# A head's Q, K and second K copy loaded and waited for chunk by chunk; scatter rows spread out; new static orders

## What was changed

A head's K is loaded as four chunks and the compressed columns (C) apart, so a head has thirteen pieces, Q, K, KW and C. Each has its own moment from which it may be issued (`step_after`), which is when the head two before it has used its place, and belongs to a group with a semaphore of its own (`piece_group`); a step waits for its groups alone. The order of the pieces differs between a head that goes up and one that goes down. In GpSimd's order the letters x, which were neighbours across the window's edge, stand fifteen items apart. The orders of all five engines are new strings; a window of ACT now starts a step later and one of SP at other items. The semaphores named `landed` are shared by all stages.

```diff
     return 1 if v == UNITS_B - 1 else v % SLOTS
-PIECES_H = 12
+EVEN_HEAD = [("Q", 0), ("Q", 1), ("Q", 2), ("Q", 3), ("W", 0), ("W", 1), ("C", 0), ("K", 0), ("K", 1), ("K", 2), ("K", 3), ("W", 2),
+             ("W", 3)]
+ODD_HEAD = [("Q", 3), ("K", 3), ("W", 3), ("Q", 2), ("K", 2), ("W", 2), ("Q", 1), ("K", 1), ("W", 1), ("Q", 0), ("K", 0), ("C", 0),
+            ("W", 0)]
 LOAD_COPIES = 2
+def rises(s):
+    return s % BODY < NC
+def step_after(s, t, k):
+    last = {"Q": k, "C": NC - 1, "K": NC - 1, "W": min(k + 1, NC - 1)}[t] if rises(s) else {"C": NC - 1}.get(t, NC - 1 - k)
+    return s - 2 * NC + last + 1
+def piece_group(rising, t, k):
+    if rising:
+        return "W%d" % k if t == "W" else "R%d" % k
+    if t == "W":
+        return "W%d" % min(k + 1, NC - 1)
+    return "R%d" % (k if t == "Q" else NC - 1)
+GROUP_SIZES = {up: collections.Counter(piece_group(up, t, k) for t, k in order) for up, order in ((True, EVEN_HEAD), (False, ODD_HEAD))}
 def items_of(eng, letter, s):
...
             "POOL x": [("rows", s)] + [("scatter", s, t) for t in range(2)] if s % BODY == 0 else [],
             "SP g": [("augdma", s, k) for k in copies], "SP t": [("store", s)],
             "SP q": [("qload", s, k) for k in range(0, copies_of(c), LOAD_COPIES)],
-            "SP h": [("hload", s, n) for n in range(PIECES_H)] if s % NC == 0 else []}[eng + " " + letter]
+            "SP h": [("hload", s, t, k) for t, k in (EVEN_HEAD if rises(s) else ODD_HEAD)] if s % NC == 0 else []}[eng + " " + letter]
 ORDER = {
-    "PE": ("ruuuvrruruurrrguururrvurrurruurrvkruruurrururuvrrugururvrurkuuruvrurururruuruvrrruuurrvurugruukuvrru"
-            "urururvrrvrurrururukururruuruvrgruuurvurrguuurvkkruururuguvrrruurururruvurrurvkruururruugvurrurruruu"
-            "rgvrurukrurururruvrr",
+    "PE": ("ruuurruruvrrururugrvurururuurrkurvuurrruuvrrugruruuvrurruruurvrukruuurrrvrurururururrvruurugrvruurru"
+            "ruururvkrururruuvgruruukrurrurvruururvkurugururvrruukrurruugurvrrruururvurgkuuurrvrruururururruvrruu"
+            "urgvrurururuurkrvurr",
             {"r": (3, 5), "u": (0, 0), "v": (-1, 0), "g": (2, 0), "k": (4, 0)}),
-    "ACT": ("eeeseeegeeeeseeekeeeeeesgeeeeekeeeeeeeeseeeeegkeeeeeeeseeeekeeeeegeeeegeeekkeeeegeseeeeeeekeeeeegees"
-            "eeegeekeeees",
-            {"e": (0, 0), "s": (-1, 0), "g": (2, 0), "k": (4, 0)}),
-    "DVE": ("rrrrrrrmrrrrrrrrrfrrrrrrrrcrrrrmrrrrrrrfrrrcrrrrmcrrrrrmrrfrrrrrrrrrcfrrmrrrrfrccrrmrrrrrrrfmrrrrrcr"
-            "rfrrrrrrmrrrrrrrcrrf",
-            {"r": (3, 5), "m": (3, 0), "f": (3, 0), "c": (4, 0)}),
-    "POOL": ("xxmafcmafcmchamfhacfmafccmafmafcmacfx",
-            {"x": (0, 0), "m": (3, 0), "a": (3, 0), "f": (3, 0), "c": (4, 0), "h": (4, 0)}),
-    "SP": ("hhhhhhthhhhhhgggtgtqqqggggtqqqggqqtqqgggggghhhhhhhhhhhhggggqggggqttggqgqtgqgqg",
-            {"h": (4, 0), "t": (-2, 0), "g": (2, 0), "q": (3, 0)}),
+    "ACT": ("egeeeeeseekeeeeesegeeeeeeeekeeeeeseeeeegeeeeeeekeeeegeekseeeeeekeegeeekeeegeeseeeegkeeeeeeeeeseeegee"
+            "eekeeseeeees",
+            {"e": (1, 0), "g": (2, 0), "s": (0, 0), "k": (4, 0)}),
+    "DVE": ("rrrrrrrrmrrrrrrrcfrrrrrmrrrrrrrrrcrrrrrrrfrrrrrmrrrrrrrfrcrrrmrrrcrrrfmrrrrcrrfrrmrrrcrfrrrmrrrrrcrr"
+            "rrfrrrrrrmrrrrrrcrrf",
+            {"r": (3, 5), "m": (3, 0), "c": (4, 0), "f": (3, 0)}),
+    "POOL": ("cmacfmafcmhafcxxmacfmacfmacfmxahcfmaf",
+            {"c": (3, 0), "m": (3, 0), "a": (3, 0), "f": (3, 0), "h": (4, 0), "x": (0, 0)}),
+    "SP": ("tggqgqqhhgtghghhhthhhqqtgghhhgqghqthhhhqggggtqqtqhggggghghhtqqgggghhhghqggqqgghg",
+            {"t": (-6, 0), "g": (-2, 0), "q": (-2, 1), "h": (0, 11)}),
 }
...
         assert N // P == 2 * (BH // 2)
         const_in = sem("b_const_in")
         filled = sem("b_filled")
-        kq_in = [sem(f"b_kq_in{i}") for i in range(2)]
+        piece_in = [{g: sem(f"b_in{i}_{g}") for g in GROUP_SIZES[i == 0]} for i in range(2)]
         qx_in = [sem(f"b_qx_in{i}") for i in range(4)]
         aug_in = [[sem(f"b_aug_in{i}_{n}") for n in range(3)] for i in range(4)]
         vh_ok = sem("b_vh_ok")
...
         def loads_through(w, r):
             f = lambda c: len(range(0, copies_of(c), LOAD_COPIES))
             return w * (16 * (f(SEQ[r % 4]) + f(SEQ[r % 4 + 4]))) + 16 * through_fourth(r, f)
+        def pieces_through(w, r, g):
+            return (w + r // BODY + 1) * (16 * GROUP_SIZES[rises(r)][g])
         def augs_through(w, r, n):
             f = lambda c: set_sizes(c)[n]
...
             run(BH // 2 - 1, cut(name, BH // 2 - 1))
             run(BH // 2, cut(name, BH // 2))
-        landed = {e: sem(f"b_landed_{e}") for e in "PDTS"}
+        landed = d["landed"]
         blk = ctx.enter_context(nc.Block())
         @blk.sync
         def _(sp):
-            def head_load(w, r, n):
+            def head_load(w, r, t, k):
                 p, head = r // NC % 2, w * HEADS_W + r // NC
-                t, k = divmod(n, PIECES_H // 3)
-                dst, src = (Q[p], K[p], KW[p])[t], d["qp_d" if t == 0 else "kp_d"][bass.ds(head, 1), :, :].rearrange("o r t -> r o t")
-                lo, hi = k * CH, TK if t == 1 and k == NC - 1 else (k + 1) * CH
-                if n == 0:
-                    wait(sp, s_full, units_before(w, r - NC))
-                    land(sp, landed["S"])
-                sp.dma_start(dst[0:QK, lo:hi].unsqueeze(1), src[:, :, lo:hi]).then_inc(kq_in[p], 16)
+                dst = {"Q": Q, "K": K, "C": K, "W": KW}[t][p]
+                src = d["qp_d" if t == "Q" else "kp_d"][bass.ds(head, 1), :, :].rearrange("o r t -> r o t")
+                lo, hi = (T, TK) if t == "C" else (k * CH, (k + 1) * CH)
+                n = step_after(r, t, k)
+                wait(sp, s_full, units_before(w, n - 1) + 1 if t == "Q" else units_before(w, n))
+                land(sp, landed["S"])
+                sp.dma_start(dst[0:QK, lo:hi].unsqueeze(1), src[:, :, lo:hi]).then_inc(piece_in[p][piece_group(rises(r), t, k)], 16)
             def step_load(w, r, k):
...
                     wait(pe, {"A": scs_ok, "G": stage_ok, "D": reduced}[who], holder_count(w, who, v))
                 c, p, par = chunk_of(s), s // NC % 2, s % 2
                 q0 = c * CH
-                if s % NC == 0 and (kind == "scs" or kind == "loc" and r == 0):
-                    pe.wait_ge(kq_in[p], (w + s // BODY + 1) * LOADS)
+                if kind == "scs" or kind == "loc" and r == 0:
+                    pe.wait_ge(piece_in[p]["R%d" % c], pieces_through(w, s, "R%d" % c))
                 if kind == "scs":
                     ov = out[:, :].rearrange("p (t n) -> p t n", t=4)
                     pe.matmul(ov[:, :, 32 * c:32 * c + 32], ident[:, :], (cmp_m if c else cmp_m0)[:, :, :], start=True, stop=False,
...
             def scores(w, s, u):
-                c, p, m, v = chunk_of(s), s // NC % 2, s % 4, before(s, units_of) + u
+                c, p, m, v = chunk_of(s), s // NC % 2, s % 4, (before(s, units_of) + u) % UNITS_B
                 unit = units_before(w, s) + u
                 wait(pe, exp_ok, unit - (1 if v in (1, UNITS_B - 1) else 2))
                 if u == 0:
...
                 if u in first_units(c):
                     n = first_units(c)[u]
                     pe.wait_ge(aug_in[m][n], augs_through(w, s, n))
+                if u == 1 and "W%d" % c in piece_in[p]:
+                    pe.wait_ge(piece_in[p]["W%d" % c], pieces_through(w, s, "W%d" % c))
                 out, segs = S[slot_of(v)], banks_of(c)[u]
                 if segs[0][0] == "L":
                     i = pe.matmul(out[:, :], ident[:, :], win_mT[:, 0:CH], start=True, stop=False, skip_group_check=True)
...
             "slot": sb("slot", [P, TT, 2], I32),
             "scat": sb("scat", [P, TT, 2], I32),
         }
+        d["landed"] = {e: ctx.enter_context(nc.semaphore(f"landed_{e}")) for e in "PDTS"}
         with nc.sbuf_tensor("V", [P, BH, TP, D], F32) as V:
             big["V"] = V
             phase_a(nc, d, big)
```

More of the change, by code:

```diff
@@ L19 @@
+import collections
 from contextlib import ExitStack
@@ L412, in put_v @@
             return copy(dst, src[:, :].rearrange("p (t h e) -> p t h e", t=2, h=H))
-        landed = {e: sem(f"a_landed_{e}") for e in "PDT"}
+        landed = d["landed"]
         blk = ctx.enter_context(nc.Block())
@@ L739, in phase_r @@
         tab_zero = sem("r_tab_zero")
-        landed = {e: sem(f"r_landed_{e}") for e in "PDT"}
+        landed = d["landed"]
         blk = ctx.enter_context(nc.Block())
@@ L925, in phase_b @@
         consts_total = 16 * (len(consts) + 4)
-        LOADS = PIECES_H * 16
         HEADS_W = 2
@@ L1024, in run @@
                     if it[0] == "hload":
-                        head_load(w, it[1], it[2])
+                        head_load(w, *it[1:])
                     elif it[0] == "qload":
@@ L1181, in exponential @@
             def exponential(w, s, u):
-                c, v = chunk_of(s), before(s, units_of) + u
+                c, v = chunk_of(s), (before(s, units_of) + u) % UNITS_B
```

(4 more changed lines are left out.)

## The program it belongs to

```python
k_c = k_pad.reshape(B, H, nb, G * D) @ Wck                   # B=4, H=16, T=2048, D=16, blocks of G=16 keys
s_b = jnp.einsum('bhtd,bhnd->bhtn', q, k_c) / scale
out_c = softmax(where(c_ok, s_b, NEG)) @ v_c                 # compressed branch
_, top_idx = jax.lax.top_k(logits_c, 4)                      # the 4 best blocks of each query
out_s = softmax(q . k of those blocks, causal) @ v           # selected branch
out_l = softmax(q . k, at most 32 back) @ v                  # local branch
out = gates[..., 0:1] * merge(out_c) + gates[..., 1:2] * merge(out_s) + gates[..., 2:3] * merge(out_l)
...
x = x + out @ Wo + ffn(xn)                                   # ffn: router, top 2 of 8 experts, capacity
```

## Where the time went without the edit

| | |
|---|---|
| median of 3 runs | 4314.47 us (4312.63 to 4319.37) |
| profiled execution | 4304.87 us, span 4303.0 us |
| mean granted TensorE clock | 0.933 of full speed |
| busy: PE, DVE, ACT, POOL | 3772.2 (88%), 2593.9 (60%), 2283.3 (53%), 1497.8 (35%) us |
| PE in 700 us of the loop (1420 to 2120 us) | 638.96 us, clock 0.96 |
| DVE in the same 700 us | 567.61 us |

### Profiler output for the unedited kernel

One profiled execution on the slowest core, in us unless ns is written; L12 is line 12 of the kernel. 1 busy time (PEld: TensorE's weight loads), 2 busy tenths in 40 slices (PEclk: granted clock), 3 DMA queues, 4 the chain that ended last, 5 costly groups with the idle time before them and its releaser, 6 DMA issues. The chain is left out here.

```text
span 4303.0 us, 96676 instructions
## 1 busy us (share of the span) xinstructions
PE 3772.2 (88%) x24596; PEld 2145.5 (50%) x24916; DVE 2593.9 (60%) x7568; ACT 2283.3 (53%) x4381; POOL 1497.8 (35%) x3256
## 2 busy tenths in 40 slices
PE   8999358998998998998999999988959999999943
PEld 6666124444444444444444444444436666666632
DVE  3333756887887887887887888877722222222233
ACT  2222146777877777777877777777821122112200
POOL 2222133444444444444444444434411111111056
PEclk9889588999999999999999999999979999999976
DMA  5454294444444443444444443344455454444466
GB/s 169 157 166 156 62 61 115 121 115 109 123 121 109 115 122 106 116 123 110 119 120 114 113 124 108 112 112 108 110 130 157 144 152 139 146 149 146 138 200 206
DMA packets 505303, 551.45 MB, mean 128 GB/s; under 512 B 109008, under 2 KB 400912, under 8 KB 505040
## 3 DMA queue, kind: packets, MB, share of 16 engines
q1 hardware_dynamic: 488464, 514.66, 44.1%
q0 software_dynamic: 16576, 34.17, 3.0%
HBM read 329.20 MB, written 187.92 MB: 120 GB/s over the span
## 5 line engine op out<-in xcount | busy, mean ns | idle before, releaser
L1191 ACT ACTIVATE b_pr<-b_scores 128x512 f32<-128x512 f32 (+1 forms) x2816 | 1495.6, 593 | 286.3 <-PE b_scores L1120 169.7
L1239 DVE TENSOR_REDUCE b_bm<-b_ring 128x32 f32<-128x512 f32 (+3 forms) x2560 | 1424.0, 604 | 207.3 <-PE b_ring L1080 180.2
L1080 PE MATMUL b_ring<-b_k,b_q 96*128 96x512 bf16 (+3 forms) x2560 | 836.1, 361 | 144.7 <-DVE b_bm L1239 121.1
L1141 PE MATMUL b_acc_sel<-b_pr,b_vh 128*32 128x512 f32 (+3 forms) x5120 | 763.3, 557 | 0.0
L1120 PE MATMUL b_scores<-b_qx,b_k 128*128 128x512 bf16 (+3 forms) x2336 | 707.8, 353 | 4.0 <-ACT b_pr L1191 2.0
L1612 ACT ACTIVATE c_hT<-c_bank,c_b 128x512 f32<-128x512 f32 x256 | 175.9, 687 | 726.1 <-PE c_bank L1581 726.1
L1320 POOL TENSOR_SCALAR b_aug<-b_rep 128x192 bf16<-128x192 f32 (+3 forms) x256 | 364.1, 1422 | 390.4 <-DVE b_rep L1263 381.4
L1080 PEld LDWEIGHTS b_ring<-b_k,b_q 96*128 96x128 bf16 x2560 | 230.1, 98 | 536.8 <-DVE b_bm L1239 307.4
L1581 PE MATMUL c_bank<-c_xT,c_w 128*128 128x512 f32 x1024 | 450.2, 598 | 9.4 <-DVE c_xT L1620 9.3
L1591 PE MATMUL c_bank<-c_w,c_hT 128*128 128x256 f32 x2048 | 450.6, 381 | 0.0
L1591 PEld LDWEIGHTS c_bank<-c_w,c_hT 128*128 128x128 f32 x2048 | 387.2, 190 | 55.1
(11 more groups left out here) (174 smaller groups left out, 4901.9 us busy)
## 6 DMA issues: line engine op xcount, KB each, us to landing
b_qx<-qp_d SPq DMA_DIRECT2D x448, 192.0 KB, 3.1
accS_d<-b_accS_s SPq DMA_DIRECT2D x192, 256.0 KB
accB_d<-b_accB_s SPq DMA_DIRECT2D x256, 128.0 KB
b_qx<-b_stage SPq DMA_DIRECT2D x960, 32.0 KB, 1.8
c_ac<-accS_d SPq DMA_DIRECT2D x104, 256.0 KB
qp_d<-a_qpart SPq DMA_DIRECT2D x192, 128.0 KB
kp_d<-a_kpart SPq DMA_DIRECT2D x192, 128.0 KB
b_q<-qp_d SPq DMA_DIRECT2D x256, 96.0 KB, 2.0
```

Source lines behind the costliest of these rows:

```text
L1080: i = pe.matmul(out[:, 0:n], Q[p][0:QK, q0 + r * P:q0 + (r + 1) * P], K[p][0:QK, kk * CH:kk * CH + n], start=True, stop=not edge)
L1141: i = pe.matmul(out, VH[p][:, j, :], pr, start=value_starts(c)[g, kind, j, q], stop=False, tile_position=(0, col), skip_group_check=True)
L1191: act.activation(PR[gpar][:, at:at + wd], S[slot_of(v)][:, 0:wd], ACT.Exp).then_inc(exp_ok, 1)
L1239: dve.tensor_reduce(bm[par][:, r, 32 * kk:32 * kk + n // G], out[:, 0:n].rearrange("p (n g) -> p n g", g=G), AX.X, ALU.max).then_inc(reduc ...
```

## A guess before measuring

TensorE was taken to bound the attention loop; of at most 8.8 us lost a window, 5 us x 30 windows = 150 us would go, giving 4165 us, between 4080 and 4285 us, with chance 0.87 for faster.

## Timing with the edit

Faster: a run takes 3.6% less time than it did.

The kernel after the change took 4161.47 us (median of 4 runs, 4154.86 to 4162.52), against 4314.62 us before: a ratio of 0.9641, 95% interval 0.9629 to 0.9653, or 153 us less. The profiled execution took 4162.52 us (span 4160.7 us), with a mean granted clock of 0.947 where it was 0.933.

A forecast was written before the change was run, and what follows sets the result against it.

The forecast's parts named there:

- TensorE sets the pace, and loses its time in one place of a window: Attention loop: TensorE busy almost without gap, except once per window, about 4.5 us idle and 3.4 us lost to the clock.
- The chain from the scatter to TensorE should go: Last scatter: GpSimd holds 7.38 us, VectorE waits 4.33 us for it, TensorE for VectorE; scatters far apart should end this.
- A head's first tile will wait for its own chunk, so its wait goes: Head's first tile waits 2.92 us for all twelve pieces, ended by KW, which it does not read; own chunk will suffice.
- A little over half of 8.8 us a window: Attention loop: of at most 8.8 us a window, 5 us were taken as gained, over 30 windows 150 us.
- The ceiling of 5.4 us of waits and 3.4 us of clock: Per window, TensorE's waits for pieces and VectorE plus clock lost after the gap: at most 8.8 us, some 260 us overall.
- VectorE and the new orders will hold TensorE up elsewhere: Attention loop: VectorE, busy 13.30 of 14 us, will hold TensorE up elsewhere and new orders bring waits; no separate size.
- The 59.75 us stall of the first window stays: First window: the single stall of 59.75 us comes from slow gate stores, which stay; counted as unchanged.
- The way to the other side: pieces one by one hold up the mask rows: SyncE's queue: pieces waiting on scores delay mask rows, TensorE stops twice a window some 3 us; near 4340 us; slower 0.09.

## Review

### Why the prediction was right, and where it was not

**The main cause.** The kernel became 3.6% faster (4161.47 us from 4314.62) because GpSimd no longer copies a scatter's rows right after the scatter before it, so that it does not stand still until that one has landed. Moving these letters apart in GpSimd's order, with all else as before, took the kernel from 4301.02 to 4122.3 us, a ratio of 0.9593; leaving them together in the whole change made it 4411.59 us, 2.6% slower than before. Loading and waiting by chunk, with the scatter and all other orders as before, gave a ratio of 0.9976.

**TensorE sets the pace, and loses its time in one place of a window.** This held. In that place it was busy 12.49 of 17 us at a clock of 0.80; after, it is 15.82 of 17 at 1.00.

**The chain from the scatter to TensorE should go.** This was the right mechanism and carried the gain: GpSimd waits for the landing, VectorE for GpSimd's selection, TensorE for ring banks that VectorE has not freed. GpSimd's wait, 155.2 us from 720 to 2820 us before, is gone, and TensorE's waits for VectorE in the tiles of block maxima fell from 93.2 to 49.0 us.

**A head's first tile will wait for its own chunk, so its wait goes.** This step failed. The wait belongs to the head that goes down, and the code puts all of K and the compressed columns into that head's first group; the diff said so, and the prediction had not read it that far. With the pieces by chunk alone the wait stayed, 52.1 us from 720 to 2820 us where it had been 46.4. It went because of the scatter. In the kernel before, the scatter's two DMAs were issued among the pieces of K and KW:

```profile
1447.72 1.07 POOL L1365 DMA_INDIRECT tab_d<-b_ti,b_si  x1 [0.37 <-issue]
1448.11 1.89 SPq L987 DMA_DIRECT2D b_kw<-kp_d  x4
1449.10 0.96 POOL L1365 DMA_INDIRECT tab_d<-b_ti,b_si  x1 [0.31 <-issue]
```

The last piece and the scatter landed within half a microsecond of each other: TensorE went on at 1457.04 and GpSimd at 1457.44 us. The last piece was issued by 1450.00 us, so it took some 7 us. With the scatter moved and the pieces unchanged TensorE went on 3.4 us after the last issue (1392.10 to 1395.47 us) without a wait for it, and never waited for a piece in 2100 us. With the scatter left in place and only GpSimd's wait for it removed, TensorE still waited 43.2 us for pieces, and the kernel took 4186.6 us against 4302.73, a ratio of 0.9728. So of the 4.1% that moving the scatter is worth, 2.7% came from the hold in GpSimd's order alone; the rest came only when the scatter no longer met the pieces.

**A little over half of 8.8 us a window.** The size held: the period fell by 4.7 us, from 80.07 to 75.40, where 5 were taken (and 30 windows, where the loop has 32). The ceiling of 5.4 us of waits and 3.4 us of clock was right in kind. TensorE's listed waits fell from 163.0 us in some 26 windows to 88.5 us in some 28, so by 3.0 us a window. Its busy time fell by 1.4 us a window, from 73.4 to 72.0 (1835.93 us in 25 windows, 1512.11 in 21), while the mean clock over these windows rose from 0.97 to 0.99. The 3.4 us were too much: they were read from one window, and over all 25 the clock was 0.967, or 2.6 us of 80.07; with the scatter alone moved, at a clock of 1.00 throughout, busy time fell by 2.3 us, to 71.2. That the forecast of 4165 us came within 4 us of the result was in part luck: "a little over half" was a judgement, the part expected from waiting by chunk did not come, the scatter alone gave 5.9 us a window (74.13 us), and the rest of the change took 1.3 us of that back.

**VectorE and the new orders will hold TensorE up elsewhere.** True in part. VectorE still stops TensorE for 62.2 us in 2100 (49.0 + 7.0 + 6.2). But the price of the new orders was not needed: pieces by chunk and scatter apart, in the old orders otherwise, gave 0.9591 against the change's 0.9641. Which of the new strings costs this was not tried; the trace shows 11.6 us of waits for mask rows and a clock of 0.99, where the kernel with the scatter alone moved has no such waits and 1.00.

**The 59.75 us stall of the first window stays.** It did, as 60.86 us under another releaser: the stores of the gates are as before.

**The way to the other side: pieces one by one hold up the mask rows.** TensorE's waits for mask rows came to those 11.6 us, 9 waits of at most 2.3 us, not to a stop of 3 us twice in every window. SyncE did wait for scores, 148.8 us in 81 times where it had been 6.5 us. But that this made the mask rows late is not shown: eight of the nine waits end 11.6 to 13.5 us after GpSimd copied a window's scatter rows (as 1465.89 after 1453.83 us), so the scatter may have delayed them here as well.

### What to carry to other kernels

Before a wait for a transfer is mended by splitting the transfer, look at what else was in the DMA queues when it landed late; here it was another engine's scatter, which ended at the same moment. An engine that waits for its own DMA before it reuses a small buffer stops everything behind it in its order: move the reuse far from the issue, or give each transfer a buffer and a count of its own. In a change with several parts, try the smallest one alone: here one string with three letters moved gave more than the whole.

### What the runs showed of the hardware that was not expected

A scatter of token ids (two indirect DMAs of 128 rows, 4 bytes each) keeps GpSimd for 0.95 to 1.08 us a DMA in the profile, but lands much later: from 720 to 2820 us of the kernel before GpSimd waited up to 7.4 us for it (155.2 us in 27 waits, 5.7 on average), and in the change with the letters together 131.4 us in 25, 5.3 on average. The Trainium skill, page "Perfetto Trace Analysis", section "DMA Instruction — SWDGE (GPSIMD)", says that the end of such a record is the end of writing descriptors and not of the data's movement; the trace agrees, with 0.96 us in the record and 7.38 us of wait behind it.

Few bytes can delay many. A piece of KW, whose median landing is 2.2 us, had its last issue done by 1450.0 us and let TensorE go at 1457.04 us, some 7 us later, with the scatter's two DMAs, 512 bytes each, out beside it. The Trainium skill, page "DMA: Bandwidth & Descriptors", section "Rules for kernel authors", says that DMAs issued from different engines run on the same 16 DMA engines and interleave; the runs agree in that pieces issued by SyncE were late beside GpSimd's scatter and not without it. The traces' single packets say more. From 720 to 2820 us of the kernel before, the packets of SyncE's DMAs took 46 ns in the median and 475 of them over 1 us; 357 of these were among the 19,668 packets that ran while a scatter's packets ran (gaps under 1 us counted in), and 118 among the other 215,010. With the scatter alone moved only 1,459 packets ran beside a scatter, and none of them took over 1 us, of 161 in all; in the kernel after the whole change it was 706 of 1,043, among 17,433 beside a scatter. Why a packet takes longer beside a scatter no run here shows.

After a gap of 2.92 us in TensorE the granted clock was 0.50, the lower level of 1.2 GHz, from 1457 to 1461 us in the kernel before: a matmul of 128x320 took 0.45 us there and 0.30 us elsewhere.

```profile
1457.00:1461.00 4.00, 3.96 (x24) 2.31 (x27) 1.61 (x3) 1.09 (x2) 2.36 (x5) 0.50 0.71 191
```
